# Top-p graph layer: the threshold halvings of step 1 regrouped over ScalarE, VectorE and GpSimd, and the 127-row tail moved in two pieces

**Trace summary.** One profiled execution on the slowest core, in us unless ns is written; L12 is line 12 of the kernel. 1 busy time (PEld: TensorE's weight loads), 2 busy tenths in 40 slices (PEclk: granted clock), 3 DMA queues, 4 the chain that ended last, 5 costly groups with the idle time before them and its releaser, 6 DMA issues.

```text
span 3641.6 us, 42870 instructions
## 1 busy us (share of the span) xinstructions
PE 2965.7 (81%) x13600; PEld 1489.9 (41%) x13650; DVE 2558.5 (70%) x5216; ACT 1897.4 (52%) x2556; POOL 1395.0 (38%) x1390
## 2 busy tenths in 40 slices
PE   3559993999999999993746588889888888888885
PEld 3325551555555555552413243434333343333442
DVE  4477677776767767773277887878878777787871
ACT  3525451454444544442245476766676676666731
POOL 3302110121111211111024276666756666666653
PEclk7879996999999999997878799999999999999997
DMA  5302121121221212211140122222222222222221
GB/s 172 103 34 92 67 81 41 61 96 59 90 86 66 96 59 89 88 62 45 34 154 28 39 75 78 75 78 64 81 70 72 81 72 70 70 75 78 71 71 55
DMA packets 150727, 271.32 MB, mean 75 GB/s; under 512 B 28821, under 2 KB 48789, under 8 KB 147090
## 3 DMA queue, kind: packets, MB, share of 16 engines
q1 hardware_dynamic: 150416, 267.89, 22.4%
HBM read 188.60 MB, written 79.23 MB: 74 GB/s over the span
## 4 chain that ended last, share of the span: by engine, by line
POOLq 15%; issue 12%; POOL 9%; DVE 6%; PE 5%; ACT 2%; DVEq 1%; DMA 1%; SPq 0%; ACTq 0%
POOLq L441 3%; POOLq L438 3%; POOLq L443 2%; POOL E L451 2%; POOL xah L477 2%; DVE masked L754 2%; POOLq L476 2%; POOLq L467 2%; POOLq L459 1%; PE pL L1088 1%; POOL zt L473 1%; POOLq L469 1%; POOL more_cols L444 1%; DVE masked L836 1%; POOL more_cols L435 1%
## 5 line engine op out<-in xcount | busy, mean ns | idle before, releaser
L585 ACT ACTIVATE ring<-pT 128x512 f16<-128x512 f32 (+1 forms) x546 | 308.7, 565 | 928.2 <-PE pT L1098 869.9
L754 DVE SCALAR_TENSOR_TENSOR masked<-E,cols 128x3327 bf16<-128x3327 f32 x166 | 615.9, 3710 | 70.7 <-POOL E L451 36.4
L1112 PE MATMUL pA<-XA,ring 128*128 128x512 f16 x1352 | 536.1, 396 | 78.9 <-ACT XN L602 78.9
L1113 PE MATMUL pA<-XA,ring 128*128 128x512 f16 x1352 | 533.6, 395 | 0.0
L1114 PE MATMUL pA<-XA,ring 128*128 128x512 f16 x1352 | 531.2, 393 | 0.0
L422 POOL TENSOR_TENSOR xah<-XN,xah 128x512 f16<-128x512 f32 x26 | 98.0, 3768 | 836.5 <-ACT XN L602 836.5
L1098 PE MATMUL pT<-ident,E 128*128 128x128 f32 x1144 | 185.4, 283 | 267.6 <-ACT ring L591 148.7
L1049 PE MATMUL pZ<-U,xT 128*128 128x512 f32 x832 | 376.9, 596 | 3.5 <-DMA U<-in_L_gnn_U_dram 2.8
L572 ACT ACTIVATE unread<-E,more_cols 128x3327 uint8<-128x3327 f32 x85 | 261.1, 3071 | 227.3 <-POOL more_cols L444 227.2
L1088 PE MATMUL pL<-K,qs 128*128 128x512 bf16 (+1 forms) x1042 | 254.3, 378 | 151.5 <-DVE E L743 116.2
L591 ACT ACTIVATE ring<-pT 128x512 f16<-128x512 f32 (+1 forms) x546 | 309.5, 567 | 0.0
(11 more groups left out here) (194 smaller groups left out, 5714.7 us busy)
## 6 DMA issues: line engine op xcount, KB each, us to landing
U<-in_L_gnn_U_dram SPq DMA_DIRECT2D x54, 1024.0 KB, 5.2
AD<-in_adj_dram SPq DMA_DIRECT2D x25, 1663.5 KB
rt_dram<-ring SPq DMA_DIRECT2D x156, 256.0 KB, 2.3
U<-rt_dram SPq DMA_DIRECT2D x156, 256.0 KB, 2.6
zt<-h_plus_z SPq DMA_DIRECT2D x52, 256.0 KB, 2.7
h_plus_z<-XN SPq DMA_DIRECT2D x26, 256.0 KB, 2.3
xa_next<-xah SPq DMA_DIRECT2D x26, 256.0 KB, 2.0
h_plus_z<-zt SPq DMA_DIRECT2D x26, 256.0 KB, 2.3
```

What stands on the lines that cost most here:

```text
L585: nc.scalar.activation(ring[slot][:, 0:m, 0:P], pT[c % 2][:, 0:m, :], ACT.Copy).then_inc(hi_made, 1)
L754: nc.vector.scalar_tensor_tensor(out=choice[:, 0:N], in0=e, scalar=c["t"], in1=e, op0=ALU.is_gt, op1=ALU.mult, accum_out=c["mass"])
L1112: nc.tensor.matmul(acc[:, :], w[:, 0:P], xhi, start=(b == 0), stop=False)
L1113: nc.tensor.matmul(acc[:, :], w[:, 0:P], xlo, start=False, stop=False)
```

**Timings so far.**

- runs shown: 3659.9, 3657.5 and 3642.35 us, median 3657.5 us
- profiled execution: 3643.89 us, span of its instructions 3641.6 us
- mean granted clock of TensorE: 0.915
- busy share of the span: PE 81%, DVE 70%, ACT 52%, POOL 38%

**Task.**

```python
S = S + eye(n)
R = S / clip(S.sum(axis=1, keepdims=True), 1e-12)
Xf, Xa = (X, X)
for s in range(2):
    A = _adj_from_feats(Xa, W1, W2, W3)   # top-p attention matrix
    Xf = R @ Xf
    Xa = A @ Xa
    Z = Z + (Xf @ U1s[s] + Xa @ U2s[s])
Y = X + Z                                  # then a layer norm, gamma, beta, and x + result
```

**Patch.** ACT does a whole halving by itself: `above_pass` (with N times -t plus twice the goal as a side product) and `mass_pass`, which ends in four one-column ACTIVATEs that move -t; two more per tile double the goal. It makes LEVELS = 4 halvings instead of 5, at the chunks that PASS_AT lists, and DVE makes 4 instead of 3. POOL loses `move_t`; its queue now holds `keep` of tile p+1 and then `finish` of tile p-1. DVE makes the mask before it loads the flag into a register and branches; where the window missed the answer of some row it makes the mask again. ACT copies the R rows of the next tile (`new_rows_of_Xf`) at the end of an iteration and not at the start of the next. SP stores the output of a tile one chunk later. The transfers of the last tile are made in two pieces, rows 0 to 111 and 112 to 126.

```diff
+    TAIL_PARTS = [(a, b) for a, b in ((0, TAIL // 16 * 16), (TAIL // 16 * 16, TAIL)) if b > a]
...
-    LEVELS = 5
+    LEVELS = 4
     MORE = 3
+    PASS_AT = (0, 0, 1, 2, 3, 3, 4, 5)
...
             def load_adj(n):
                 sp.wait_ge(turned, last_of("R", n - 1) + 1)
                 if n == T - 1:
-                    sp.dma_start(AD[0:TAIL, 0:N], adj[full:N, :]).then_inc(adj_in, 16)
+                    for a, b in TAIL_PARTS:
+                        sp.dma_start(AD[a:b, 0:N], adj[full + a:full + b, :]).then_inc(adj_in, 16)
...
                 if n == T - 1:
-                    sp.dma_start(out[full:N, :], x_rows[0:TAIL, :]).then_inc(out_stored, 16)
+                    for a, b in TAIL_PARTS:
+                        sp.dma_start(out[full + a:full + b, :], x_rows[a:b, :]).then_inc(out_stored, 16)
...
-                if q == 1 and 3 <= p <= T + 1:
+                if q == 2 and 3 <= p <= T + 1:
                     store_out(p - 3)
                     load_z(1, p - 2)
                     load_x(p - 2)
...
-            for k in range(LEVELS):
-                move_t(1, k)
             pool.wait_ge(gb_in, 32)
             keep(0)
-            for p in range(T + 2):
-                for k in range(LEVELS):
-                    if p + 2 < T:
-                        move_t(p + 2, k)
-                    if k == 0 and p >= 2:
-                        finish_scale(p - 2)
-                    if k == 1 and p >= 2:
-                        finish_rows(p - 2)
+            for p in range(T + 1):
                 if p + 1 < T:
                     keep(p + 1)
+                if p >= 1:
+                    finish(p - 1)
...
-            def level(n, k):
-                e, par = E[1][n % 3][:, 0:N], n % 2
-                if k == 0:
-                    act.wait_ge(exp_made, 2 * (T + n + 1))
-                else:
-                    act.wait_ge(t_moved, (n - 1) * LEVELS + k)
-                nc.scalar.activation(unread[:, :], e, ACT.Sign, bias=minus_t[par], accum_out=signs[par]).then_inc(signs_made, 1)
+            def double_goal(n):
+                par = n % 2
                 act.drain()
-                nc.scalar.activation(unread[:, :], e, ACT.Relu, bias=minus_t[par], accum_out=above_t[par]).then_inc(above_made, 1)
+                nc.scalar.activation(need, S_part[par][1], ACT.Copy, scale=2 * P_TOP)
+                act.drain()
+                nc.scalar.activation(goal2[par], S_part[par][0], ACT.Identity, bias=need, scale=2 * P_TOP)
+
+            def above_pass(n, k):
+                e, par = E[1][n % 3][:, 0:N], n % 2
+                if k == 0:
+                    double_goal(n)
+                act.drain()
+                nc.scalar.activation(need, minus_t[par], ACT.Identity, bias=goal2[par], scale=float(N))
+                nc.scalar.activation(unread[:, :], e, ACT.Sign, bias=minus_t[par], accum_out=signs[par])
+
+            def mass_pass(n, k):
+
+                e, par, step_up = E[1][n % 3][:, 0:N], n % 2, ratio(k + 1)
+                act.drain()
+                nc.scalar.activation(unread[:, :], e, ACT.Relu, bias=minus_t[par], accum_out=above_t[par])
+                act.drain()
+                nc.scalar.activation(short, signs[par], ACT.Identity, bias=need, scale=minus_t[par])
+                act.drain()
+                nc.scalar.activation(side, above_t[par], ACT.Sign, bias=short, scale=-2.0)
+                act.drain()
+                nc.scalar.activation(factor, side, ACT.Identity, bias=middle[k], scale=-(step_up - 1 / step_up) / 2)
+                act.drain()
+                moved = nc.scalar.activation(minus_t[par], minus_t[par], ACT.Copy, scale=factor)
+                if k == LEVELS - 1:
+                    moved.then_inc(t_moved, 1)
...
-                if q == 0 and p < T:
-                    new_rows_of_Xf(1, p)
...
                 if q == LAG + 3 and p < T:
                     take_xT(T + x_number(1, "R", p))
+                    if p + 1 < T:
+                        new_rows_of_Xf(1, p + 1)
...
-                    if 1 <= q <= LEVELS:
-                        level(p + 2, q - 1)
+                    for u in range(2 * LEVELS):
+                        if PASS_AT[u] == q:
+                            (mass_pass if u % 2 else above_pass)(p + 2, u // 2)
...
-                dve.drain()
+                last = nc.vector.tensor_reduce(flag_i[0:1, :], four, AX.X, ALU.max)
+                if then is None:
+                    dve.drain()
+                else:
+                    number, work = then
+                    last.then_inc(checked, 1)
+                    work()
+                    dve.wait_ge(checked, number)
                 return dve.value_load(flag_i[0:1, 0:1], min_val=0, max_val=1)
...
-                settle_counts(e, i % 2, 1)
-                flag_kept(e)
-                if i >= 2:
-                    dve.wait_ge(xnA_made, T + i - 1)
-                else:
-                    dve.wait_ge(xnA_made, T)
-                nc.vector.reciprocal(rinv[i % 2], c["kept"])
+                count_equals(e)
+                dve.wait_ge(xnA_made, T + max(0, i - 1))
+
+                def kept():
+                    flag_kept(e)
+                    nc.vector.reciprocal(rinv[i % 2], c["kept"])
+
+                with dve.If(any_flag((i + 1, kept)) != 0):
+                    dve.drain()
+                    narrow_or_all(e, i % 2, 1)
+                    kept()
+                    dve.drain()
+                with dve.Else():
+                    dve.drain()
                 dve.drain().then_inc(flagged_made, 1)
```

More of the change, by code:

```diff
@@ L144, in build_top_p_gnn @@
         mx8 = cols[:, 36:36 + NCH]
-        more_cols = sb("more_cols", [P, 24], f32)
+        more_cols = sb("more_cols", [P, 28], f32)
         S_part = [[more_cols[:, 2 * i + h:2 * i + h + 1] for h in range(2)] for i in range(2)]
-        above_t, signs, minus_t, pool_goal = [[more_cols[:, 4 + 2 * k + i:5 + 2 * k + i] for i in range(2)] for k in range(4)]
-        pool_mass, pool_up = [more_cols[:, 12 + k:13 + k] for k in range(2)]
+        above_t, signs, minus_t, goal2 = [[more_cols[:, 4 + 2 * k + i:5 + 2 * k + i] for i in range(2)] for k in range(4)]
+        need, short = [more_cols[:, 12 + k:13 + k] for k in range(2)]
         adj_part = [more_cols[:, 14 + h:15 + h] for h in range(2)]
         var_y, root_y, tmp_y, seed_y = [more_cols[:, 16 + k:17 + k] for k in range(4)]
+        side, factor = [more_cols[:, 20 + k:21 + k] for k in range(2)]
+        middle = [more_cols[:, 22 + k:23 + k] for k in range(LEVELS)]
         halving = sb("halving", [P, ALL_PASSES], f32)
@@ L217, in _ @@
                     load_w()
-            sp.dma_start(XBf[0:TAIL, T - 1, :], x[full:N, :]).then_inc(x_in[2], 16)
+            for a, b in TAIL_PARTS:
+                sp.dma_start(XBf[a:b, T - 1, :], x[full + a:full + b, :]).then_inc(x_in[2], 16)
             sp.dma_start(AD[:, 0:N], adj[0:P, :]).then_inc(adj_in, 16)
@@ L336, in load_x @@
                 if n == T - 1:
-                    sp.dma_start(x_rows[0:TAIL, :], x[full:N, :]).then_inc(x_rows_in, 16)
+                    for a, b in TAIL_PARTS:
+                        sp.dma_start(x_rows[a:b, :], x[full + a:full + b, :]).then_inc(x_rows_in, 16)
                 else:
@@ L379, in _ @@
             store_out(T - 1)
-            sp.wait_ge(out_stored, 16 * T)
+            sp.wait_ge(out_stored, 16 * (T - 1 + len(TAIL_PARTS)))
         @block.gpsimd
@@ L405, in add_eye @@
             def add_eye(n):
-                pool.wait_ge(adj_in, 16 * (n + 1))
+                pool.wait_ge(adj_in, 16 * (n + 1) if n < T - 1 else 16 * (n + len(TAIL_PARTS)))
                 w = min(N, (n + 1) * P) - n * P
@@ L451, in keep, with finish @@
                     nc.gpsimd.tensor_tensor(e[:, a:b], choice[:, a:b], e[:, a:b], ALU.mult).then_inc(kept_made, 1)
-            def finish_scale(n):
+            def finish(n):
                 ops = nc.gpsimd
-                pool.wait_ge(x_rows_in, 16 * (n + 1))
+                pool.wait_ge(x_rows_in, 16 * (n + 1) if n < T - 1 else 16 * (n + len(TAIL_PARTS)))
                 ops.tensor_tensor(x_rows, x_rows, beta_rows, ALU.add)
@@ L694, in _ @@
                 nc.vector.memset(halving[:, k:k + 1], ratio(k, WHOLE_SPAN))
+            for k in range(LEVELS):
+                nc.vector.memset(middle[k], (ratio(k + 1) + 1 / ratio(k + 1)) / 2)
             nc.vector.memset(flags[:, :], 0.0)
@@ L710, in stats_of_x @@
                     if i == tiles_of[0]:
-                        dve.wait_ge(x_in[k], 16 if k < 2 else 32)
+                        dve.wait_ge(x_in[k], 16 if k < 2 else 16 + 16 * len(TAIL_PARTS))
                 mean_and_variance(XBf[:, i, :])
@@ L847, in count_equals, with any_flag @@
                 dve.drain()
-            def any_flag():
+            def any_flag(then=None):
                 c = col
@@ L883, in search_all, with narrow_or_all @@
                 count_equals(e)
-            def settle_counts(e, par, s):
```

(17 more changed lines are left out.)

25 lines of the change are left out of this document (5 added, 20 removed).

**After the run.** Run time went down by 4.9%.

The changed kernel takes 3476.07 us (median of 4 runs, 3471.36 to 3477.4); the kernel before takes 3654.64 us (median of 4). The ratio is 0.9514, 95% interval 0.9487 to 0.954. The forecast was 3475 us, range 3385 to 3560. The profiled execution after has a span of 3475.3 us and a time of 3477.4.

What follows compares the result with a forecast made beforehand. The prediction saw a ring of engines holding each other up, plus slow 127-row transfers. 3643.9 - 51.3 - 6.0 - 10.3 - 111.5 + 6 = 3470.8 us for the profiled execution, given as a median of 3475, range 3385 to 3560.

Steps and rivals of the forecast that it cites:

- The tail: Last tile's transfers in two pieces: -51.3 us for adj, -6.0 for x and -10.3 for the output at the end.
- The diagnosis: Last adj load: its 127 rows go through one DMA engine, taking 65.1 us and making VectorE stand 51.29 us.
- the 15 rows: Second piece of the last tile's transfers: 0.5 to 7.7 us beside or behind the first piece, taken as 2.
- rival 3: Tail: both pieces go through the same engine one after the other, the 67.6 us stay, 3543 us; chance 0.04.
- x at the start: Last x load at the program's start: no gain, since VectorE needs it only after 14 tiles.
- Tiles 0 to 2: Step 1's first tiles, outside the steady pace: +6 us, between -3 and +16, from fourth passes, branch waits and a remade mask.
- VectorE's side of the loop: Step 1: a tile takes 59.5 us, range 58.4 to 61.4, instead of 64.35; -111.5 us over 23 tiles.
- ScalarE's side: Step 1 with four halvings and 22 small instructions: 49.5 us a tile, at most 54.
- TensorE's side: Step 1: an iteration takes 54.9 us plus 0 to 3, under VectorE's 59.5; small waits at chunks 3 and 5, 2 us.
- Rival 1: Step 1: ScalarE's bursts still make TensorE wait for ring copies, the period stays 64.35 us, 3587 us; chance 0.13.
- Rival 2: Step 1: VectorE gains more and TensorE's 55 to 57 us a tile set the pace, 3395 us; chance 0.12.
- Rival 4: Step 1: ScalarE's queue becomes the bound through dearer small instructions; slower, 3751 us at 1.4 us each; chance 0.03.

Runs made afterwards that it cites:

- after_113: The changed kernel with the last tile's pieces cut as 113 and 14 rows instead of 112 and 15: 3538.14 us, ratio 0.9685 to the kernel before.
- split_four_halvings: The kernel before with the tail in two pieces and four halvings instead of five on ScalarE, GpSimd still moving thresholds: 3574.89 us, 64.62 us a tile.
- after_branch_first: The changed kernel with the flag loaded and the branch taken before the mask, as in the kernel before: 3547.31 us, 62.84 us a tile.
- after_small_twice: The changed kernel with four of each halving's five one-column ACTIVATEs made twice, 16 more a tile: 3463.85 us, 59.24 us a tile.
- split_and_mask_first: The kernel before with the tail in two pieces and the mask made before the branch, GpSimd still moving thresholds: 3540.78 us, 62.61 us a tile.
- even: The changed kernel with five halvings on ScalarE, passes at chunks (0, 1, 1, 2, 3, 3, 4, 5, 6, 6): 3417.31 us, 57.64 us a tile.
- after_levels5_early: The changed kernel with five halvings on ScalarE, passes at chunks (0, 1, 1, 2, 3, 3, 4, 4, 5, 6): 3353.11 us, 54.81 us a tile.

**Why the prediction was right, and where it was not.**

**The tail.** The diagnosis held: the whole of VectorE's 51.29 us went, and its line waits for nothing. adj was used 10.7 us after its issue against "some 10", and the end gained 16.1 against 16.3. For the 15 rows, bounded by 0.5 and 7.7 us and taken at 2, the measured thing is the whole: both pieces have landed after 10.6 us, where 128 rows take 7.5. after_113 shows that the row count does it, not the splitting. The Trainium skill, "DMA: Bandwidth & Descriptors", section "Why a DMA increments its semaphore by 16 and not by 1", says that a transfer runs on the largest number of engines up to 16 that divides its number of rows. The runs agree for 127 and 113 rows (some 26 and 25 GB/s) and for 112 (while the two pieces moved, 0.83 of the 16 engines were busy). The Trainium skill, "DMA: Bandwidth & Descriptors", section "Rules for kernel authors", says not to bother with two transfers to disjoint halves, as they run one after the other on the same engines; this was rival 3. The two pieces do take longer than one load of 128 rows, by 3.1 us, but 127 rows in one took 65.1, so here the measurement decides for the split.

One term of the tail was put at nothing and is not: x at the start. The prediction asked when VectorE needs these rows, and not what stands behind them in SP's queue. The first stores of h stand there, and VectorE waits for them; the two pieces bring some 10 us.

**Tiles 0 to 2.** +7.1 us against +6. Tile 1 is 0.7 us longer than before, and tile 2, which makes its mask twice, 6.4. The terms that the prediction names (8.8 and 6.8, less the branch waits) come to 10 to 14, so its +6 did not follow from them.

**VectorE's side of the loop.** 59.60 us a tile against 59.5. By its terms: the fourth pass 17.63 - 13.23 = +4.40 against +4.4; the branch 3.4 us less at the flag and 0.64 found again behind the mask, against 1.33 to 2.6 and 0.5; window and counts 1.46 less than the mean tile before, against 0 to 1.7, while between split_four_halvings and after_branch_first the same two parts lose 2.0. From mask to first pass the sum had 8.9 us and 0.5 for a late branch; it is 9.79. The upper end of its range, 61.4, takes off nothing for the branch; with the 1.33 taken off it is 60.1. `keep` begins 0.56 us after the mask on average, against "within 0.5". These misses cancel to 0.1 us a tile; the number was better than its parts.

**ScalarE's side was mis-sized.** The step was "47.17 us hold five halvings", plus the exchange of halvings and small instructions, "together 49.5 us, at most 54". Measured over the first 22 tiles (the last has no halvings of a later tile left to make): 961.75 / 22 = 43.7 us a tile after, and 952.06 / 22 = 43.3 before. The row of one iteration in the earlier trace rows was the error: that window of 65 us held six Relu passes where a tile has five, and eight pairs of ring copies where a tile has seven, while the mean over the tiles was there to be read. The small instructions themselves were sized well. A halving (ScalarE's timeline after, to be set beside the earlier trace rows):

```profile
2525.21 3.06 ACT L562 ACTIVATE unread<-E,more_cols 128x3327 uint8<-128x3327 f32 x1
...
2528.42 3.07 ACT L568 ACTIVATE unread<-E,more_cols 128x3327 uint8<-128x3327 f32 x1
...
2531.65 0.39 ACT L570 ACTIVATE more_cols<-more_cols 128x1 f32<-128x1 f32 x1
2532.11 0.29 ACT L572 ACTIVATE more_cols<-more_cols 128x1 f32<-128x1 f32 x1
2532.47 0.30 ACT L574 ACTIVATE more_cols<-more_cols 128x1 f32<-128x1 f32 x1
2532.84 0.29 ACT L576 ACTIVATE more_cols<-more_cols 128x1 f32<-128x1 f32 x1
```

From one start to the next are 0.36 to 0.46 us, against 0.4 taken. The mis-sizing had no consequence for the time, as after_small_twice shows with 4.8 us more of ScalarE.

**TensorE's side** held in size, not in kind: its waits for ScalarE are (56.5 + 2.4) / 23 = 2.6 us a tile against "2 us by my walk", but the walk derives them from the ring copies, which make 0.1. The rest is the wait for the copy of the A rows (72.6 us in all before, 56.5 after), which it does not name. TensorE waits for VectorE, not the other way, as forecast.

**The rivals.** Rival 1 (the bursts go on stopping TensorE) would have shown ring-copy waits above 100 us; they are 2.4. Rival 2 (TensorE paces) did not come with four halvings; its mechanism showed with five laid out early. Rival 4 needed small instructions of 1.2 us. What the prediction did not see is how the parts depend on each other: it summed them on VectorE's chain. But one halving less for ScalarE (split_four_halvings) gives +0.37 us a tile in the old kernel, and the mask ahead of the branch (split_and_mask_first) gives -1.64 there and -3.24 in the new one. By these runs the old kernel had two chains of nearly one length, VectorE's and that of ScalarE with GpSimd, and only the change as a whole shortens both.

That the total came within 1 us of 3475 is in part luck: the start gained by x and lost by the layer norm's waits, neither of which was in the sum, and the loop's misses cancelled.

**What to carry to other kernels.**

Look first for the stretch in which every engine stands, and there compare the transfer's bytes per us with a neighbour's: a row count without a large divisor cost 67 us here at adj and the end, and a second issue for each transfer mended it. Look also at what stands behind such a transfer in the same queue: at the start that cost some 10 us more, though nobody needed the rows themselves so early. In a ring, add up each engine's chain from mark to mark rather than its busy share, and take such sums over many tiles, as a window of one tile can hold parts of two; where two chains are of one length, no part of a change can be judged alone. Put the load of a flag and its branch behind work that does not depend on it, and once the bound has moved, look again at when, not only on which engine, the rest of the work is issued: two chunk numbers made the last 64 us here (even to early).

**What the runs showed of the hardware.**

The wait behind VectorE's register load and branch is not a constant: 1.33 us in one tile of before, 3.23 us on average and up to 6.8 us in after_branch_first. What makes it long was not tried.

GpSimd's one-column instructions still stretch beside VectorE's passes, now in `finish`, where nobody waits for them. Timeline of GpSimd in the tile shown above:

```profile
2526.25 0.34 POOL L459 TENSOR_SCALAR more_cols<-more_cols 128x1 f32<-128x1 f32 x1 [0.17 <-issue]
2526.77 3.43 POOL L461 TENSOR_SCALAR more_cols<-more_cols 128x1 f32<-128x1 f32 x1 [0.18 <-issue]
```

The pass of VectorE that began at 2526.39 ends at 2530.08, and GpSimd's second instruction at 2530.20. The 7.02 us of the earlier trace rows lie beside VectorE's running sum in the same way (0.14 us behind it at the start, 0.07 at the end). The Trainium skill, "SBUF — State Buffer", section "SBUF: two separate sides", says that the two engines share a pair of ports under an exclusive lock, held for a whole instruction by whichever starts first, and that a VectorE instruction with two SBUF inputs takes it against a GpSimd instruction that reads SBUF. These times agree with it: VectorE's pass reads the row as both of its inputs, and it began first.

TensorE's granted clock in the loop rises as a tile gets shorter: 0.91 to 0.93 at 64.1 to 64.6 us a tile, 0.95 at 59.60, 0.97 at 57.71, 0.99 at 54.81 (means over both levels). So a gain elsewhere makes TensorE's own work shorter: it is busy 1249.92 us in the 23 tiles before, 1209.76 after, 1172.28 in after_levels5_early.
